# Eight blocks of a routed expert layer rewritten as one block that works position by position

## The chip, the cores and the metric

The kernel runs on one core of a Trainium2 chip, as one program of many blocks. The metric is the device time of one execution in microseconds (us); the lower the better. Engines: PE (TensorE, matrix products), DVE (VectorE), ACT (ScalarE), POOL (GpSimd, which also issues the indirect transfers), SP (SyncE, which issues the other transfers). Each engine takes its instructions in order.

## What is computed

The reference is a stack of seven layers on `x` of shape (4, 1024, 128), f32. Two of them, called m0 and m1 in the kernel, are the same function with the same weights; the change touches only these two:

```python
ln1 = _layernorm(hidden_states, ln1_weight, ln1_bias)
qkv = jnp.einsum('sbh,oh->sbo', ln1, qkv_weight)     # 16 query heads, 4 key and value heads of 8 channels
scores = jnp.einsum('qbhd,kbhd->bhqk', q, k) * scale # over the FIRST axis: 4 positions, causal
attn = jax.nn.softmax(scores, axis=-1)
hidden_after_attn = hidden_states + proj_out
ln2 = _layernorm(hidden_after_attn, ln2_weight, ln2_bias).reshape(-1, H_)
logits = ln2 @ router_weight.T                       # 16 experts, the best 2 of each token
pos = (jnp.cumsum(onehot, axis=0) * onehot).sum(-1) - 1
keep = pos < cap                                     # 640 places per expert
buf = buf.at[exp_idx, pos_c].add(ln2[tok] * keep[:, None].astype(dtype))
h1 = jax.nn.gelu(jnp.einsum('ech,efh->ecf', buf, moe_w1))
h2 = jnp.einsum('ecf,ehf->ech', h1, moe_w2)
return hidden_after_attn + moe_out.reshape(S_, B_, H_)
```

The first axis of `x` (4 entries) is the axis that this attention runs over, so a position has 1024 tokens, that is 8 tiles of 128 tokens, and position s sees positions 0 to s. An expert's place for a token is the count of earlier choices of that expert, over all tokens in order.

## The kernel before

`xs` holds the stream on chip: 128 partitions (tokens of a tile) by 32 tiles by 128 channels. `attention_and_experts` (L1656) runs the layer as blocks one behind the other; a block ends when all its engines have ended.

1. `layernorm_twice` (L312): statistics of 8 chunks of four tiles on DVE, the root on ACT, the normalised rows for the residual on POOL (L416, into `zt`), the rows for attention on DVE and ACT into a ring, turned by PE (L407) and copied by ACT into `hT` (channels on partitions).
2. `token_products` (L1687) with 192 columns: queries, keys and values, tokens on partitions; DVE copies them out (L1733).
3. `across_batches` (L1737): attention on DVE alone, each step waiting for the last. Spread keys over four query heads (L1765), product (L1773) and sum over 8 channels (L1774) for each of the 10 pairs of positions, maxima and shifts (L1778, L1779), one exponential on ACT (L1801), sums, reciprocals (L1785), and weighted sums of values (L1788 to L1795).
4. `project_tokens` (L1805): DVE stages four tiles, PE turns them (L1846), ACT copies (L1863), PE multiplies (L1852), DVE adds into `zt` (L1834).
5. `layernorm` (L148) of `zt`: statistics (L211, L215), ring, turns, a POOL copy of the ring into `z` (L309), and at its end DVE adds `zt` to `xs` (L243).
6. `route` (L1866): `token_products` with 16 columns for the logits; then DVE finds the best 2 of 16 (L1916, L1918), builds 0/1 marks, PE turns them to have experts on partitions, DVE runs one sum along all 4096 tokens (L1935), PE turns that back, and DVE computes gates, places and slots (down to L1952).
7. `dispatch` (L1979): POOL issues 64 indirect transfers (L1991), two for each tile, that write the rows of `z` to the slots of `buf` in memory, and waits for all.
8. `experts` (L2053): SP loads the rows of one expert after the other (L2100), PE, ACT and DVE compute, POOL writes the results back by indirect transfers (L2233).

The order inside a block is written out per engine, with semaphores between the engines:

```python
            pool.wait_ge(k.zeroed, 16 * FILLED)
            for t in range(NT):
                for n in range(2):
                    pool.indirect_dma_start(buf, bass.IndirectOffsetOnAxis(ap=slot[:, n, t:t + 1], axis=0),
                                            z[:, t, :], None).then_inc(s_sc, 16)
            pool.wait_ge(s_sc, before + 16 * 2 * NT)
```

Of the kernel before, what the change touches and what calls it, by code (L numbers as in the profile page):

```python
# [1655 lines left out]
def attention_and_experts(nc, k, tag, ins, scr, xs, finish):  # L1656


    p = lambda n: ins["L1_ffn_" + n]
    with ExitStack() as outer:  # L1660
        co = Ctx(nc, outer, tag)
        zt = co.sb("zt", [P, NT, P])
        hT = co.sb("hT", [P, N])
        layernorm_twice(nc, k, tag + "a", xs, zt, linear_view(hT), p("ln1_weight"), p("ln1_bias"))
        with ExitStack() as mid:
            cm = Ctx(nc, mid, tag + "q")
            q = cm.sb("q", [P, NT, P])
            kv = cm.sb("kv", [P, NT, 64])
            kx = cm.sb("kx", [P, NT, P])
            token_products(nc, k, tag + "qkv", hT, k.ins["qkv_T"], 192, [(q, 0, P), (kv, P, 64)])  # L1670
            across_batches(nc, k, tag + "x", q, kv, kx)
            project_tokens(nc, k, tag + "o", q, k.ins["proj_T"], zt)
        z = co.sb("z", [P, NT, ROW])
        layernorm(nc, k, tag + "c", zt, zdst=z[:, :, 0:P], hT=linear_view(hT), gain=p("ln2_weight"), bias=p("ln2_bias"), add_to=xs)
        gate = co.sb("gate", [P, 2, NT])
        slot = co.sb("slot", [P, 2, NT], U32)
        route(nc, k, tag + "r", hT, gate, slot, z)
        dispatch(nc, k, tag + "d", z, slot, scr.bufs[k.gp.uses])
        experts(nc, k, tag + "e", p("ln2_weight"), p("ln2_bias"), scr.bufs[k.gp.uses], scr.back)
# [7 lines left out]
def token_products(nc, k, tag, hT, w_dram, F, dsts):  # L1687

    W = 256 if F > 128 else F
    with ExitStack() as st:  # L1690
        c = Ctx(nc, st, tag)
        w = c.sb("w", [P, F])
        ring = c.sb("ring", [P, 2, CH])
        prod = c.ps("prod", [P, 2, 2, CH])
        s_ld, s_h, s_mm, s_cp = (c.sem(n) for n in ("loaded", "staged", "products", "copied"))
        ND = len(dsts)
        block = st.enter_context(nc.Block())

        @block.sync
        def _(sp):  # L1700
            sp.dma_start(w[:], w_dram).then_inc(s_ld, 16)

        @block.scalar
        def _(act):
            act.sem_inc(s_mm, 2)
            with act.Fori(0, NC // 2) as i:
                for g in range(2):

                    act.wait_ge(s_mm, 2 * i + g + 1)
                    act.activation(ring[:, g, :], hT[:, ds(i * 2 * CH + g * CH, CH)], ACT.Copy).then_inc(s_h, 1)  # L1710

        @block.tensor
        def _(pe):
            pe.wait_ge(s_ld, 16)
            with pe.Fori(0, NC // 2) as i:
                for g in range(2):
                    pe.wait_ge(s_h, 2 * i + g + 1)
                    pe.wait_ge(s_cp, 2 * ND * (2 * i + g + 1))
                    for t in range(4):
                        last = pe.matmul(prod[:, g, t // 2, (t % 2) * W:(t % 2) * W + F], ring[:, g, t * P:(t + 1) * P],  # L1720
                                         w[:], start=True, stop=True)
                    last.then_inc(s_mm, 1)

        @block.vector
        def _(dve):
            dve.sem_inc(s_cp, 4 * ND)
            with dve.Fori(0, NC // 2) as i:
                for g in range(2):
                    dve.wait_ge(s_mm, 2 * i + g + 3)
                    for half in range(2):  # L1730
                        src = prod[:, g, half, 0:2 * W].rearrange("p (t f) -> p t f", t=2)
                        for dst, lo, n in dsts:
                            dve.tensor_scalar(dst[:, ds(8 * i + 4 * g + 2 * half, 2), :], src[:, :, lo:lo + n],  # L1733
                                              1.0, None, ALU.mult).then_inc(s_cp, 1)


def across_batches(nc, k, tag, q, kv, kx):  # L1737


    I = QT  # L1740
    R = I * 16
    with ExitStack() as st:
        c = Ctx(nc, st, tag)
        sc = c.sb("sc", [P, 10, R])
        prod = c.sb("prod", [P, 2, R * 8])
        acc = c.sb("acc", [P, R * 8])
        m = c.sb("m", [P, 4, R])
        s_dve, s_exp = c.sem("dve_steps"), c.sem("exp")
        block = st.enter_context(nc.Block())
        at = lambda s: s * (s + 1) // 2  # L1750

        @block.vector
        def _(dve):
            steps = [0]

            def step(ins):

                steps[0] += 1
                ins.then_inc(s_dve, 1)
                dve.wait_ge(s_dve, steps[0])  # L1760

            def spread(first):

                for r in range(4):
                    step(dve.tensor_copy(kx[:].rearrange("p i (h r d) -> p (i h) r d", h=4, r=4)[:, :, r, :],  # L1765
                                         kv[:, :, first:first + 32].rearrange("p i (h d) -> p i h d", d=8)))

            spread(0)
            qv = lambda s: q[:, s * I:(s + 1) * I, :].rearrange("p i n -> p (i n)")
            kxv = lambda s: kx[:, s * I:(s + 1) * I, :].rearrange("p i n -> p (i n)")  # L1770
            for s in range(4):
                for j in range(s + 1):
                    step(dve.tensor_tensor(prod[:, j % 2, :], qv(s), kxv(j), ALU.mult))  # L1773
                    step(dve.tensor_reduce(sc[:, at(s) + j, :], prod[:, j % 2, :].rearrange("p (r d) -> p r d", d=8),  # L1774
                                           AX, ALU.add))
            for s in range(4):
                rows = sc[:, at(s):at(s) + s + 1, :]
                step(dve.tensor_reduce(m[:, s, :], rows.rearrange("p s r -> p r s"), AX, ALU.max))  # L1778
                step(dve.tensor_tensor(rows, rows, m[:, s:s + 1, :].broadcast_to([P, s + 1, R]), ALU.subtract))  # L1779
            spread(32)  # L1780
            dve.wait_ge(s_exp, 1)
            for s in range(4):
                rows = sc[:, at(s):at(s) + s + 1, :]
                step(dve.tensor_reduce(m[:, s, :], rows.rearrange("p s r -> p r s"), AX, ALU.add))
            step(dve.reciprocal(m[:], m[:]))  # L1785
            for s in range(4):
                rows = sc[:, at(s):at(s) + s + 1, :]
                step(dve.tensor_tensor(rows, rows, m[:, s:s + 1, :].broadcast_to([P, s + 1, R]), ALU.mult))  # L1788
                for j in range(s + 1):
                    pj = sc[:, at(s) + j, :].unsqueeze(2).broadcast_to([P, R, 8])  # L1790
                    dst = qv(s) if j == 0 else prod[:, 0, :]
                    step(dve.tensor_tensor(dst.rearrange("p (r d) -> p r d", d=8),
                                           kxv(j).rearrange("p (r d) -> p r d", d=8), pj, ALU.mult))
                    if j > 0:
                        step(dve.tensor_tensor(qv(s), qv(s), prod[:, 0, :], ALU.add))  # L1795

        @block.scalar
        def _(act):

            act.wait_ge(s_dve, 36)  # L1800
            act.activation(sc[:].rearrange("p s r -> p (s r)"), sc[:].rearrange("p s r -> p (s r)"), ACT.Exp,  # L1801
                           scale=float(8 ** -0.5)).then_inc(s_exp, 1)


def project_tokens(nc, k, tag, a, w_dram, zt):  # L1805

    with ExitStack() as st:
        c = Ctx(nc, st, tag)
        w = c.sb("w", [P, P])
        ring = c.sb("ring", [P, 2, 4, P])  # L1810
        aT = c.sb("aT", [P, 2, CH])
        turned = c.ps("turned", [P, 2, CH])
        y = c.ps("y", [P, 2, CH])
        s_ld, s_r, s_t, s_c, s_y, s_x = (c.sem(n) for n in ("loaded", "staged", "turned", "copied", "products", "added"))
        block = st.enter_context(nc.Block())

        @block.sync
        def _(sp):
            sp.dma_start(w[:], w_dram).then_inc(s_ld, 16)

        @block.vector
        def _(dve):
            dve.sem_inc(s_t, 2)
            dve.sem_inc(s_x, 2)
# [731 lines left out]
```

## Time and profile before

| what | value |
|---|---|
| median of three runs | 3432.92 us (3427.03 to 3433.7) |
| the profiled execution, its own time | 3423.41 us |
| its span, first to last instruction | 3421.7 us |
| PE busy | 2292.8 us, 67% of the span |
| DVE busy | 1867.1 us, 55% |
| ACT busy | 1233.5 us, 36% |
| POOL busy | 397.4 us, 12% |
| mean granted PE clock | 0.825 of 2.4 GHz |

Busy times of engines overlap, so they don't add up to the span. The granted clock of PE has two levels, 0.5 (1.2 GHz) and 1.0 (2.4 GHz); a mean between them says for which share of a stretch each was granted. In rows of instructions, "x8" merges eight of a kind, and a time in brackets is the idle time before them and what ended it. An f32 product of PE shows as two instructions.

### The profile page before, as it was taken

How to read it: one execution, taken by the hardware profiler on the slowest of the kernel's cores; microseconds unless marked ns; L12 is line 12 of the kernel's file. 1: busy time of each engine (PE TensorE's matmuls, PEld its weight loads, DVE VectorE, ACT ScalarE, POOL GpSimd, SP SyncE). 2: the span in 40 equal slices, each digit the busy share in tenths (PEclk: the TensorE clock that was granted, in tenths of full speed). 3: DMA queues.
4: the chain of work that ended last, by engine and by line, in shares of the span. 5: the costliest groups of instructions: out<-in, count | busy, mean ns of one | idle time of the engine just before them, and what ended most of it. 6: DMA issues, size and time to landing. Idle time of an engine off the chain costs nothing. (4 is left out here: it accounts for less than half of the span.)

```text
span 3421.7 us, 48691 instructions
## 1 busy us (share of the span) xinstructions
PE 2292.8 (67%) x13288; PEld 1205.3 (35%) x13288; DVE 1867.1 (55%) x5632; ACT 1233.5 (36%) x1975; POOL 397.4 (12%) x448
## 2 busy tenths in 40 slices
PE   3569999999473287669999999976140737614073
PEld 1124343443251165324344344425130525413052
DVE  4666666665437862656556565635860135586013
ACT  2315454555245444524444444432030313303031
POOL 0100000000020000000000000002016440201644
PEclk9869999999786588779999999987565868856586
DMA  3263534340110002521212112112001430000144
GB/s 114 87 124 61 98 61 98 61 99 15 43 53 3 3 5 69 146 84 42 63 39 59 46 47 58 46 52 79 1 0 48 129 96 3 2 1 1 46 121 130
DMA packets 169432, 199.33 MB, mean 58 GB/s; under 512 B 27936, under 2 KB 109472, under 8 KB 169120
## 3 DMA queue, kind: packets, MB, share of 16 engines
q1 hardware_dynamic: 151552, 173.52, 20.2%
q0 software_dynamic: 9216, 19.02, 1.7%
q10 hardware_dynamic: 8448, 4.20, 0.4%
q8 instruction: 100, 1.64, 0.2%
q14 instruction: 116, 0.95, 0.1%
HBM read 126.89 MB, written 69.76 MB: 57 GB/s over the span
## 5 line engine op out<-in xcount | busy, mean ns | idle before, releaser
L810 ACT ACTIVATE at_probs<-at_score 128x1024 f32<-128x1024 f32 (+7 forms) x1024 | 653.7, 650 | 869.7 <-PE at_score L735 535.0
L835 DVE CUSTOM_DVE_ANT_0 at_masked<-at_mx,g_maskw 128x512 bf16<-128x512 f32 (+3 forms) x1024 | 482.8, 486 | 180.7 <-PE at_mx L701 176.5
L701 PE MATMUL at_mx<-at_K,at_Q 96*128 96x512 bf16 (+7 forms) x1536 | 465.2, 343 | 119.6 <-DVE at_mpart L835 39.5
L733 PE MATMUL at_score<-at_Q,at_K 96*128 96x512 bf16 (+7 forms) x1536 | 503.7, 332 | 24.7 <-issue 14.3
L735 PE MATMUL at_score<-at_Q,at_K 98*128 98x512 bf16 (+7 forms) x1536 | 506.8, 330 | 0.0
L831 DVE TENSOR_REDUCE at_mpart<-at_mx 128x1 f32<-128x512 f32 x512 | 353.5, 690 | 259.4 <-PE at_mx L701 240.3
L755 PE MATMUL at_outp<-at_probs,at_vop 128*32 128x512 f32 (+6 forms) x3072 | 445.4, 497 | 0.0
L701 PEld LDWEIGHTS at_mx<-at_K,at_Q 120*128 120x128 bf16 (+1 forms) x1536 | 148.2, 98 | 440.7 <-DVE at_mpart L835 197.7
L733 PEld LDWEIGHTS at_score<-at_Q,at_K 120*128 120x128 bf16 (+1 forms) x1536 | 149.6, 97 | 334.6 <-issue 178.3
L738 PE MATMUL at_score<-g_maskkq,g_identb 128*128 128x128 bf16 x1024 | 225.3, 220 | 0.0
L925 POOL MEMSET n_spread<- 16x128 f32 (+1 forms) x2 | 0.7, 354 | 1536.6 <-POOLq L536 1536.6
L755 PEld LDWEIGHTS at_outp<-at_probs,at_vop 128*32 128x32 f32 (+1 forms) x3072 | 125.1, 122 | 108.5 <-issue 61.5
L735 PEld LDWEIGHTS at_score<-at_Q,at_K 122*128 122x128 bf16 (+1 forms) x1536 | 151.1, 98 | 21.9 <-issue 1.7
L1991 POOL DMA_INDIRECT buf<-m_z,m_slot x128 | 122.9, 960 | 114.5 <-PEq L1981 76.1
L738 PEld LDWEIGHTS at_score<-g_maskkq,g_identb 128*128 128x128 bf16 x1024 | 101.7, 99 | 52.0 <-issue 3.1
L893 DVE COPY at_osb<-at_outp 128x1024 f32<-128x1024 f32 x48 | 58.8, 1224 | 77.6 <-PE at_outp L755 77.6
L835 DVE DVE_READ_ACCUMULATOR2_ANT at_mpart<- 128x1 f32 x1024 | 85.1, 83 | 0.3
L2233 POOL DMA_INDIRECT back<-m1e_ye,m1e_target x80 | 76.6, 958 | 55.6 <-DVE m1e_ye L2224 32.5
L2233 POOL DMA_INDIRECT back<-m0e_ye,m0e_target x80 | 76.6, 958 | 54.4 <-DVE m0e_ye L2224 31.3
L2155 PE MATMUL m1e_turned<-g_ident,m1e_xe 128*128 128x128 f32 x80 | 12.5, 292 | 98.4 <-DMA m1e_xe<-buf 98.4
L2155 PE MATMUL m0e_turned<-g_ident,m0e_xe 128*128 128x128 f32 x80 | 12.0, 283 | 98.3 <-DMA m0e_xe<-buf 98.3
L1495 PE MATMUL wkv_out<-wkv_wo,wkv_y 128*128 128x128 f32 x64 | 15.0, 429 | 90.8 <-DVE b_zt L1474 54.2
(470 smaller groups left out, 3375.2 us busy)
## 6 DMA issues: line engine op xcount, KB each, us to landing
at_Q<-q SPq DMA_DIRECT2D x192, 128.0 KB, 2.8
at_Q<-qr SPq DMA_DIRECT2D x72, 256.0 KB, 7.0
at_K<-kr SPq DMA_DIRECT2D x72, 256.0 KB, 8.6
q<-p_pieces SPq DMA_DIRECT2D x40, 384.0 KB, 3.2
at_K<-k SPq DMA_DIRECT2D x168, 64.0 KB, 2.4
buf<-g_zeros SPq DMA_DIRECT2D x32, 325.0 KB, 4.9
o<-at_osb SPq DMA_DIRECT2D x64, 128.0 KB
n_oc<-o SPq DMA_DIRECT2D x8, 1024.0 KB, 4.9
```

The lines of the kernel that those rows point to most:

```text
L701: pe.matmul(bank[:, 0:hi - lo], Q0[0:R, g % 4, j, qt * P:(qt + 1) * P], K0[0:R, g % 4, j % KG, lo:hi], start=True, stop=True).then_inc(s_m ...
L733: pe.matmul(bank, K0[0:R0, g % 4, j % KG, kb * P:(kb + 1) * P], Q0[0:R0, g % 4, j, lo:hi], start=True, stop=False)
L735: last = pe.matmul(bank, K1[0:R1, g % 2, j % KG, kb * P:(kb + 1) * P], Q1[0:R1, g % 2, j, lo:hi], start=False, stop=not diag)
L738: last = pe.matmul(bank[:, 0:P], k.identb[:], k.maskkq[:], start=False, stop=True)
L755: last = pe.matmul(outp[M * j:M * (j + 1), half, lo - half * CH:CH], vop[:, g % 2, kb, j % VG, :], probs[:, kb % 2, j, lo:hi], start=(kb = ...
L810: act.activation(probs[:, kb % 2, j, kb * P:T], src, ACT.Exp, scale=cf.scale).then_inc(s_exp, 1)
L831: dve.reduce_max(mpart[:, part, j, qt:qt + 1], mx[:, u % 2, 0:w], AX).then_inc(s_mxf, 1)
L835: dve.tensor_tensor_reduce(masked[:, u % 2, 0:w], mx[:, u % 2, 0:w], k.maskw[:, CH - w:CH], 1.0, NEG, ALU.add, ALU.max, mpart[:, part, j, ...
L893: dve.tensor_copy(osb[:, g % 2, :], outp[:].rearrange("p h t -> p (h t)")).then_inc(s_oev, 1)
L1991: pool.indirect_dma_start(buf, bass.IndirectOffsetOnAxis(ap=slot[:, n, t:t + 1], axis=0), z[:, t, :], None).then_inc(s_sc, 16)
L2155: last = pe.transpose(turned[:, t * P:(t + 1) * P], xe[:, g, t, 0:P], k.ident[:])
L2233: pool.indirect_dma_start(back, bass.IndirectOffsetOnAxis(ap=target[:, e, t:t + 1], axis=0), ye[:, e % YR, t, :], None).then_inc(s_o[e % Y ...
```

## The change

The first seven blocks become one, `mix_and_dispatch`. Attention works with channels on partitions: queries, keys and values are products with the weights stationary, the keys' and values' weights loaded with each head repeated four times (eight transfers in pieces of 8 values). The product of query and key is one DVE step of 1024 columns; a product on PE with a 0/1 matrix (`sel`) sums the 8 channels of each head; another 0/1 matrix (`spread`) spreads the probabilities back over channels; DVE weighs the values, and PE multiplies by the output weights, summing over positions. Places come from products with 0/1 matrices (`upto`, `ones`) instead of turns and a running sum. The work is split by position (8 tiles), each engine has a written order, and POOL dispatches a position when its slots are there. The add of `zt` to `xs` moves to the start of DVE's work in `experts`.

```diff
-        layernorm_twice(nc, k, tag + "a", xs, zt, linear_view(hT), p("ln1_weight"), p("ln1_bias"))
-            token_products(nc, k, tag + "qkv", hT, k.ins["qkv_T"], 192, [(q, 0, P), (kv, P, 64)])
-            across_batches(nc, k, tag + "x", q, kv, kx)
-            project_tokens(nc, k, tag + "o", q, k.ins["proj_T"], zt)
-        layernorm(nc, k, tag + "c", zt, zdst=z[:, :, 0:P], hT=linear_view(hT), gain=p("ln2_weight"), bias=p("ln2_bias"), add_to=xs)
-        route(nc, k, tag + "r", hT, gate, slot, z)
-        dispatch(nc, k, tag + "d", z, slot, scr.bufs[k.gp.uses])
+            mix_and_dispatch(nc, k, Ctx(nc, mid, tag + "x"), p, xs, zt, gate, scr.bufs[k.gp.uses])
+        experts(nc, k, tag + "e", p("ln2_weight"), p("ln2_bias"), scr.bufs[k.gp.uses], scr.back, xs, zt)
...
+        sp.dma_start(w[:, 0, :], k.ins["qkv_T"][:, 0:P]).then_inc(s_w, 16)
+        for n in range(2):
+            for r in range(4):
+                sp.dma_start(w[:, 1 + n, :].rearrange("p (h r d) -> p h r d", h=4, r=4)[:, :, r, :],
+                             k.ins["qkv_T"][:, P + 32 * n:P + 32 * n + 32].rearrange("p (h d) -> p h d", d=8)).then_inc(s_w, 16)
...
+        for s in range(S):
+            pool.wait_ge(s_fza, 4 * s + 4)
+            pool.wait_ge(s_h, H_STEPS * (s + 1))
+            for t in range(TS * s, TS * (s + 1)):
+                for n in range(2):
+                    pool.indirect_dma_start(buf, bass.IndirectOffsetOnAxis(ap=slot[:, n, t:t + 1], axis=0),
+                                            z[:, t, :], None).then_inc(s_out, 16)
...
+        def products(s):
+            dve.wait_ge(s_freed, FILLED_AT[f"K{s}b"])
+            if s > 1:
+                dve.wait_ge(s_sc, s - 1)
+            for j in range(s + 1):
+                dve.tensor_tensor(prod[:, j, :], q[:, s % 2, :], kx[:, j, :], ALU.mult).then_inc(s_m, 1)
...
+        def weigh(s):
+            dve.wait_ge(s_freed, FILLED_AT[f"V{s}b"])
+            for b in range(TS):
+                u = TS * (s - 1) + b
+                dve.wait_ge(s_ex, u + 1)
+                if u >= 3:
+                    dve.wait_ge(s_pj, u + 6)
+                dve.tensor_tensor(wv[:, u % 3, 0:s + 1, :], vx[:, 0:s + 1, b * P:(b + 1) * P], ex[:, b % 2, 0:s + 1, :],
+                                  ALU.mult).then_inc(s_wv, 1)
...
+        dve.wait_ge(s_ag, 4 * NC)
+        residual(0)
+        products(1)
+        normalise_again(0)
+        shift_scores(1)
+        products(2)
+        probabilities(1)
+        weigh(1)
+        dve.wait_ge(s_made, 11)
+        choose(0)
+        shift_scores(2)
+        residual(1)
+        assign(0)
+        probabilities(2)
+        normalise_again(1)
+        products(3)
+        weigh(2)
+        choose(1)
+        shift_scores(3)
+        residual(2)
+        assign(1)
+        probabilities(3)
+        normalise_again(2)
+        weigh(3)
+        choose(2)
+        residual(3)
+        assign(2)
+        normalise_again(3)
+        choose(3)
+        assign(3)
...
+        def scores(s):
+            pe.wait_ge(s_m, PRODUCTS_BY[s])
+            if s > 1:
+                pe.wait_ge(s_s1, 2 * s - 2)
+            for b in range(TS):
+                last = pe.matmul(sc[:, 0:s + 1, :], sel[:, (7 - b) * 16:(7 - b) * 16 + P], prod[:, 0:s + 1, b * P:(b + 1) * P],
+                                 start=(b == 0), stop=(b == TS - 1))
+            last.then_inc(s_sc, 1)
...
+        def values(s):
+            pe.wait_ge(s_s2, 3 * s)
+            spread_probs(s, 0)
+            for b in range(TS):
+                if b + 1 < TS:
+                    spread_probs(s, b + 1)
+                out_block(s, b)
...
+        pe.wait_ge(s_w, 16 * 11)
+        turn(0)
+        turn(1)
+        turn(2)
+        project("V", 0)
+        turn(3)
+        project("K", 0)
+        turn(4)
+        out_first()
+        turn(5)
+        project("Q", 1)
+        project("K", 1)
+        turn(6)
+        project("V", 1)
+        turn(7)
+        pe.wait_ge(s_made, 13)
+        scores(1)
+        turn_again(0)
+        project("Q", 2)
+        project("K", 2)
+        route(0)
+        scores(2)
+        values(1)
+        project("V", 2)
+        places(0)
+        project("Q", 3)
+        project("K", 3)
+        turn_again(1)
+        values(2)
+        route(1)
+        scores(3)
+        project("V", 3)
+        places(1)
+        turn_again(2)
+        values(3)
+        route(2)
+        places(2)
+        turn_again(3)
+        route(3)
+        places(3)
...
+            dve.tensor_tensor(xs[:], xs[:], zt[:], ALU.add).then_inc(s_add, 1)
             homes(0)
```

All products before PE's output, and the output itself, stay f32. `turn`, `project`, `turn_again` share two PSUM banks (`bank`), which ACT frees by copying them out in a fixed order; `out_block(s, b)` is s + 1 products of 128 columns, `spread_probs(s, b)` one product of 128 (s + 1) columns. `choose(s)` is eight maxima, eight index lookups and six steps; `assign(s)` fifteen steps that end with the slots of position s.

## Rows read from the trace of the kernel before

**Rows 1.** Busy us by stretch: length, PE, PEld, DVE, ACT, POOL, PEclk, DMA, GB/s.
```profile
2356.70:2385.90 29.20, 8.69 (x32) 5.72 (x32) 18.38 (x112) 15.21 (x33) 25.45 (x32) 0.53 0.01 1
...
2403.50:2468.60 65.10, 0.00 (x0) 0.00 (x0) 61.53 (x61) 2.55 (x2) 0.00 (x0) 0.52 0.00 0
2468.60:2492.40 23.80, 15.07 (x96) 13.21 (x96) 8.28 (x16) 4.45 (x8) 0.00 (x0) 0.81 0.01 3
2492.40:2573.40 81.00, 32.52 (x160) 26.88 (x160) 52.75 (x242) 26.53 (x51) 9.00 (x11) 0.54 0.00 1
2573.40:2661.16 87.76, 0.00 (x0) 0.00 (x0) 0.00 (x0) 0.00 (x0) 61.50 (x64) 0.50 0.15 49
2961.05:3262.74 301.69, 68.03 (x352) 56.68 (x352) 150.26 (x463) 53.51 (x102) 95.81 (x107) 0.57 0.05 15
```

**Rows 2.** Timeline, m0: first and last dispatch, and the experts' first transfer.
```profile
2573.43 1.20 POOL L1991 DMA_INDIRECT buf<-m_z,m_slot  x1 [38.44 <-PEq L1981]
...
2653.17 0.96 POOL L1991 DMA_INDIRECT buf<-m_z,m_slot  x1 [0.30 <-issue]
2661.16 0.33 SPq L2089 DMA_DIRECT2D m0e_gb<-in_L_ffn_ln_weight  x1
```

**Rows 3.** Timeline, m0: DVE's steps of the attention.
```profile
2406.49 1.23 DVE L1773 TENSOR_TENSOR m0x_prod<-m0q_q,m0q_kx 128x1024 f32<-128x1024 f32 x1
...
2434.40 1.02 DVE L1778 TENSOR_REDUCE m0x_m<-m0x_sc 128x128 f32<-128x512 f32 x1
2435.45 0.69 DVE L1779 TENSOR_TENSOR m0x_sc<-m0x_sc,m0x_m 128x512 f32<-128x512 f32 x1
...
2442.92 3.35 DVE L1785 RECIPROCAL m0x_m<-m0x_m 128x512 f32<-128x512 f32 x1
```

**Rows 4.** Timeline, m0: DVE's steps of the second norm and of routing.
```profile
2492.57 0.87 DVE L211 BATCH_NORM_STATS2 m0c_stats<-m_zt 128x6 f32<-128x128 f32 x4 [0.42 <-PEq L1807]
2493.59 0.38 DVE L215 BATCH_NORM_AGGREGATE m0c_mv<-m0c_stats 128x2 f32<-128x6 f32 x4
...
2534.29 2.54 DVE L1916 MAX8 m0rs_top<-m0r_logits 128x8 f32<-128x16 f32 x32 [0.33 <-PEq L1690]
...
2570.55 0.23 DVE L1945 TENSOR_TENSOR m_gate<-m_gate,m0rs_keep 128x64 f32<-128x64 f32 x1
```

**Rows 5.** Timeline, m0: ACT's table load and one copy of 512 columns.
```profile
2358.35 1.28 ACT L376 ACT_TABLE_LOAD   x1 [74.70 <-DVE m0a_std L349]
...
2472.87 0.60 ACT L1863 ACTIVATE m0o_aT<-m0o_turned 128x512 f32<-128x512 f32 x1 [32.51 <-PE m0o_turned L1846]
```

**Rows 6.** Timeline, m0: PE's f32 products (two instructions each).
```profile
2479.93 2.05 PE L1852 MATMUL m0o_y<-m0o_w,m0o_aT 128*128 128x128 f32 x16 [0.33 <-ACT m0o_aT L1863]
...
2519.64 13.83 PE L1720 MATMUL m0rl_prod<-m0rl_w,m0rl_ring 128*128 128x16 f32 x64 [5.38 <-DMA m0rl_w<-in_router_T]
...
2668.05 2.04 PE L2164 MATMUL m0e_pre<-m0e_xT,m0e_w 128*128 128x512 f32 x2 [1.08 <-issue]
2669.89 0.64 PE L2165 MATMUL m0e_pre<-m0e_xT,m0e_w 128*128 128x128 f32 x2
...
2682.69 1.02 PE L2164 MATMUL m0e_pre<-m0e_xT,m0e_w 128*128 128x512 f32 x2
2683.55 0.38 PE L2165 MATMUL m0e_pre<-m0e_xT,m0e_w 128*128 128x128 f32 x2
```

**Rows 7.** DMA issues (count, KB each, median us to landing).
```profile
m0e_xe<-buf SPq DMA_DIRECT2D x16, 325.0 KB, 3.3
...
m0rl_w<-in_router_T SPq DMA_DIRECT2D x1, 8.0 KB, 1.7
```

**Rows 8.** Timeline, m0: two POOL copies, and DVE's add beside the last.
```profile
2511.83 0.61 POOL L309 COPY m_z<-m0c_ring 128x512 f32 x1 [1.62 <-ACT m0c_ring L271]
...
2512.44 4.41 DVE L243 TENSOR_TENSOR g_xs<-g_xs,m_zt 128x4096 f32<-128x4096 f32 x1
...
2513.26 4.06 POOL L309 COPY m_z<-m0c_ring 128x512 f32 x1 [0.82 <-ACT m0c_ring L271]
```

More of the change, by code:

```diff
@@ L1661, in attention_and_experts @@
         co = Ctx(nc, outer, tag)
+        gate = co.sb("gate", [P, 2, NT])
         zt = co.sb("zt", [P, NT, P])
[L1663 to L1664 removed]
         with ExitStack() as mid:
[L1666 to L1669, printed above, removed]
[L1670 to L1679 removed]
+            mix_and_dispatch(nc, k, Ctx(nc, mid, tag + "x"), p, xs, zt, gate, scr.bufs[k.gp.uses])
+        experts(nc, k, tag + "e", p("ln2_weight"), p("ln2_bias"), scr.bufs[k.gp.uses], scr.back, xs, zt)
         with ExitStack() as st:
@@ L1682, in attention_and_experts @@
         k.gp.uses += 1
[L1687 to L1734, printed above, removed]
@@ L1737, in across_batches @@
[L1737 to L1802, printed above, removed]
@@ L1805, in project_tokens @@
[L1805 to L1824, printed above, removed]
-            with dve.Fori(0, NC // 2) as i:
-                for g in range(2):
-                    dve.wait_ge(s_t, 2 * i + g + 1)
-                    dve.tensor_scalar(ring[:, g, :, :], a[:, ds(8 * i + 4 * g, 4), :], 1.0, None,
-                                      ALU.mult).then_inc(s_r, 1)
-                for g in range(2):
-                    dve.wait_ge(s_y, 2 * i + g + 3)
-                    zv = zt[:, ds(8 * i + 4 * g, 4), :]
-                    dve.tensor_tensor(zv, zv, y[:, g, :].rearrange("p (t n) -> p t n", t=4), ALU.add).then_inc(s_x, 1)
-        @block.tensor
-        def _(pe):
-            pe.sem_inc(s_c, 2)
-            pe.wait_ge(s_ld, 16)
-            with pe.Fori(0, NC // 2) as i:
-                for g in range(2):
-                    pe.wait_ge(s_r, 2 * i + g + 1)
-                    pe.wait_ge(s_c, 2 * i + g + 1)
-                    for t in range(4):
-                        last = pe.transpose(turned[:, g, t * P:(t + 1) * P], ring[:, g, t, :], k.ident[:])
-                    last.then_inc(s_t, 1)
-                for g in range(2):
-                    pe.wait_ge(s_c, 2 * i + g + 3)
-                    pe.wait_ge(s_x, 2 * i + g + 1)
-                    for t in range(4):
-                        last = pe.matmul(y[:, g, t * P:(t + 1) * P], aT[:, g, t * P:(t + 1) * P], w[:], start=True, stop=True)
-                    last.then_inc(s_y, 1)
-        @block.scalar
-        def _(act):
-            act.sem_inc(s_y, 2)
-            with act.Fori(0, NC // 2) as i:
-                for g in range(2):
-                    act.wait_ge(s_t, 2 * i + g + 3)
-                    act.wait_ge(s_y, 2 * i + g + 1)
-                    act.activation(aT[:, g, :], turned[:, g, :], ACT.Copy).then_inc(s_c, 1)
@@ L1979, in dispatch @@
-def dispatch(nc, k, tag, z, slot, buf):
-    with ExitStack() as st:
-        s_sc, before = k.gp.scattered, 16 * 2 * NT * k.gp.uses
-        block = st.enter_context(nc.Block())
-        @block.gpsimd
-        def _(pool):
-            pool.wait_ge(k.zeroed, 16 * FILLED)
-            for t in range(NT):
+S = NB
+TS = NT // S
+SUBS = ["TA0", "TA1", "TA2", "V0a", "V0b", "TA3", "K0a", "K0b", "TA4", "TA5", "Q1a", "Q1b", "K1a", "K1b", "TA6", "V1a",
+        "V1b", "TA7", "TF0a", "TF0b", "Q2a", "Q2b", "K2a", "K2b", "V2a", "V2b", "Q3a", "Q3b", "K3a", "K3b", "TF1a", "TF1b",
+        "V3a", "V3b", "TF2a", "TF2b", "TF3a", "TF3b"]
@@ L2050, in _, with experts @@
             sp.wait_ge(stored, 16 * NC)
-def experts(nc, k, tag, gain, bias, buf, back):
+def experts(nc, k, tag, gain, bias, buf, back, xs, zt):
     CT, YR = CAP // P, k.gp.DEPTH
```

495 lines of the change are left out of this document (395 added, 100 removed).

## The prediction

> **What bounds the kernel now.** I read the stage windows first. The eight stages of a routed layer are eight blocks, one behind the other; the first layer takes 2661.16 - 2356.70 = 304.5 us from its first instruction to the first transfer of the experts, the second 301.7 us [rows 1, 2]. No engine is full: in 301.7 us DVE works 150.3, POOL 95.8, PE 68.0, ACT 53.5 [rows 1]. What the reader should see is that the busy engine changes from row to row. The first norm ends with POOL (25.45 of 29.2 us); attention is DVE alone (61.5 of 65.1); the dispatch is 87.8 us in which only POOL moves [rows 1]. Within the dispatch, 64 indirect transfers start (2653.17 - 2573.43)/63 = 1.266 us apart, and 8.0 us pass from the start of the last to the next block [rows 2]. The page's chain of waits holds only the last instructions and says nothing here. So the two layers' 606 us are a sum of stages, each with its own bound, and the change lays them beside each other.
>
> **What the change removes.** All eight blocks and their boundaries. Of the work itself: DVE's ten reductions over 8 channels, eight copies that spread keys and values, the running sum; PE's 32 + 64 turns around the output projection and the places. The 4.4 us residual add moves to the start of the experts, where DVE has nothing until the first expert rows land; there it costs nothing, and if that cover were gone, 4.4 us a layer.
>
> **What it adds.** Prices first. On DVE a 1024-column product is 1.23 us, a maximum over 512 columns 1.02, an elementwise step on 512 columns 0.69, a reciprocal of 512 columns 3.35, so some 0.95 for 128 [rows 3]. Statistics of four tiles are 0.87 + 0.38 us, 32 maxima 2.54, a step on 64 columns 0.23 [rows 4]. With these one position costs DVE: residual and statistics 2 x 0.69 + 2 x 1.33 = 4.1 (1.33 with the small step that follows); choosing experts 3.5 (eight maxima, eight lookups, six steps); assigning places 3.5 (twelve steps of about 0.2 and three of 0.4). Attention on DVE is 9 products (11), shifts and probabilities (10), 24 weighings of 0.42 to 0.69 (13.4). With the first norm (18.4) and the second (6.3) DVE has 104 us, against 150 before. ACT has 56 us by its own rows, against 53.5; it now changes between the square root's and the exponential's table eight times instead of four, 1.28 us each [rows 5].
>
> PE gets what DVE loses, in f32. A 512-column product takes 1.84 us at 1.2 GHz (2668.05 to 2669.89) and 0.86 at 2.4; eight 128-column products take 2.05 at 2.4; 32 routing products 13.83 [rows 6]. Projections are 22 of 512 columns, sums of scores (256 + 384 + 512) x 8 columns = 18 of 512, spreads of probabilities 18 more; 80 output products of 128 columns. That is 58 x 0.86 + 10 x 2.05 + turns 9 + routing 14 + places 4 = 97 us at 2.4 GHz, 178 at 1.2. Before it was 68.0. Which level is granted matters: in the output projection, PE busy 15.07 of 23.8 us, the mean was 0.81; in the other rows of m0 it is near 0.5 [rows 1]. I take 2.4 GHz inside dense stretches and add 2 or 3 us for each cold start.
>
> **The path through the new block**, in us from its start. In-order queues make it zigzag.
> - Weights: PE waits for all eleven transfers, eight of them in 512 pieces of 32 bytes. No row shows such pieces. Small loads land in 1.7 us, an expert's 640 pieces of 520 bytes in 3.3 [rows 7]. If all overlap: 15 issues of some 0.35 us [rows 2] and one landing, 7 us. If nothing overlaps: 8 x 3.3, about 26. I take (3.3 - 1.7) x 512/640 = 1.3 us each behind five issues: 2 + 8 x 1.3 + 1.7 = 14.
> - Norm and projections of 8 chunks: ACT per chunk (15.21 - 1.28)/8 = 1.74, and ten copies of 0.60 [rows 1, 5], 20 us, two chunks partly done while the weights load. It hands to PE and back with two banks for all products: 26 (32 if PE stays at 1.2 GHz). At 40.
> - Second norm of position 0, its turn, queries and keys of position 2: 9. At 49.
> - Products of position 2 (3.7); its scores on PE (5.1 + 3 cold); values of position 1, a spread and two outputs per block, 8 x (0.43 + 0.51) = 7.5, DVE waiting inside. At 68.
> - DVE: choose 0, shift 2 (1.2), residual 1, assign 0: 12.3. At 80.5 POOL may dispatch position 0.
> - DVE 2.1 + 1.6 + 4.9; values of position 2: 8 x 1.41 + 3 = 14.3. At 103.
> - Route 1 (3.5 + 0.6 copy), scores 3 (6.9 + 2, choose 1 beneath), shift 1.7, residual 2, assign 1: at 126 dispatch 1. Probabilities 2.7, norm and turn 4.1, values 3: 8 x 1.88 + 4. At 151.5.
> - Route 2 (4.1), choose 2, residual 3, assign 2: at 167 dispatch 2. Position 3 follows some 16 us later, at 183, before POOL has issued position 2 (16 x 1.266 = 20.2), so POOL is now the bound.
> - Dispatch 2 and 3: 32 x 1.266 = 40.5, then the tail, 8.0 from the last start. At **214**.
>
> POOL's earlier work is hidden: its constants, the 25.45 us of normalised rows [rows 1], which end near 33, and dispatches 0 and 1, which have over 20 us of slack each.
>
> **The sum.** 304.5 - 214 = 90.5 and 301.7 - 214 = 87.7: 178 us less. The profiled execution took 3423.4 us (span 3421.7), which gives 3245; the median of the runs shown, 3432.9, is 9.5 us above it, so I forecast 3255.
>
> One row speaks against an overlap of POOL with DVE: a copy of four tiles, usually 0.61 us, took 4.06 beside DVE's 4.41 us add, and ended with it [rows 8]. The Trainium skill, "SBUF — State Buffer", section "Who interferes with whom", has it as an exclusive lock: a DVE instruction with two SBUF inputs holds off a GpSimd instruction that reads SBUF, and DVE in its two-port modes holds off descriptor writing too. The trace agrees for the copy; no row shows it for an indirect transfer. By the rule the last dispatches would wait behind up to 4 us of DVE's steps, and the forecast would be 3263; dispatches 0 and 1 have slack.
>
> **Rivals.**
> - *TensorE stays at 1.2 GHz* because the zigzag leaves gaps, as it did through routing (0.54 over 81 us [rows 1]). Path terms that grow: first phase 6, queries and keys 3, scores 3 + 6, values 8 + 9 + 13: about 47. Block 261; 304.5 - 261 + 301.7 - 261 = 84 less: 3349 on the median's scale.
> - *Weights land early and the clock holds*: 214 - 6 - 11 of cold starts = 197, 212 less: 3221.
> - *It does not do what it says*: the dispatch is held until all positions are placed (POOL is in order, and a held instruction holds all 64). 183 + 64 x 1.266 + 6.7 = 271: 64 less, 3369. Against it: each position has its own wait, counted in DVE's order.
> - *Slower: the queues do not overlap.* In the output projection, where PE, ACT and DVE already hand four-tile groups round, 15.07 + 8.28 + 4.45 = 27.8 us of work took 23.8, only 1.17 at a time [rows 1]. At that ratio and 1.2 GHz, (178 + 104 + 56)/1.17 = 289, plus weights 14 and the tail 48: 351, 96 us more in all: 3529. It decides from PE work of (304.5 - 62) x 1.17 - 160 = 124 us on, between its 97 and 178. Against it: the positions have independent work, and orders are written to interleave it.
>
> **How the numbers follow.** Forecast 0.62; clock low 0.16; all well 0.10; dispatch held 0.05; no overlap 0.05; 0.02 for a cancellation within 0.2%, about what a measurement of this kernel can tell from no change. Range: down past 3221 by the hand-offs I rounded up, to 3205; up to the low clock, 3350. Outside are the held dispatch, no overlap and the edges, some 0.15. Faster 0.93, same 0.02, slower 0.05.
>
> **What would show it.** First PE turn 14 us into the block; POOL's indirect transfers in groups of 16, with gaps before the second and third and none before the fourth; the last group 1.266 us apart; granted clock near 1.0 inside values and scores; block length 214. A first dispatch after 110, or a clock of 0.5 in the values of position 3, proves me wrong; so does a gap before the fourth group, since then the chain of position 3 and not POOL ends the block.

## The result, and the profile after

| what | before | after |
|---|---|---|
| median of the runs | 3432.03 us | 3190.48 us (3188.49 to 3197.12) |
| ratio, 95% interval | | 0.930 (0.9285 to 0.9319) |
| span of the profiled execution | 3421.7 us | 3188.6 us |
| block of the first layer, m0, to the experts' first transfer | 304.5 us | 183.9 us |
| block of the second layer, m1 | 301.7 us | 185.2 us |

The kernel is faster by 241.5 us, and the forecast was 178. The median lies 64.5 us below the forecast and 14.5 below the low end of the range: the direction was right and the size was not. The two blocks are shorter by 120.6 + 116.5 = 237.1 us, and the span by 233.1; the other 4.0 lie ahead of the first block, which begins at 2360.7 instead of 2356.7 us. So the whole question is why the block is 184 us long and not 214.

First the stage windows of m0 of the changed kernel, which answer to [rows 1] (same columns: length, then busy us of PE, PEld, DVE, ACT and POOL, the granted clock, DMA share, GB/s; the last line is the whole block):

```profile
2360.69:2369.60 8.91, 0.00 (x0) 0.00 (x0) 8.43 (x49) 3.66 (x8) 8.71 (x18) 0.66 0.35 32
2369.60:2391.60 22.00, 19.76 (x73) 11.17 (x74) 17.06 (x84) 16.29 (x36) 22.00 (x27) 0.83 0.01 1
...
2436.10:2446.40 10.30, 9.71 (x62) 7.95 (x63) 4.33 (x9) 0.00 (x0) 7.86 (x9) 1.00 0.14 45
2446.40:2455.10 8.70, 8.70 (x34) 4.87 (x33) 3.12 (x30) 0.28 (x1) 5.58 (x6) 1.00 0.16 54
...
2463.50:2468.50 5.00, 1.74 (x8) 1.75 (x9) 3.10 (x9) 2.18 (x5) 4.08 (x4) 0.50 0.12 40
2468.50:2484.90 16.40, 16.40 (x84) 11.34 (x82) 5.51 (x8) 1.02 (x2) 11.82 (x13) 0.87 0.16 54
...
2511.00:2544.60 33.60, 0.00 (x0) 0.00 (x0) 0.00 (x0) 0.00 (x0) 20.16 (x21) 0.50 0.14 44
2360.69:2544.60 183.91, 101.01 (x464) 67.67 (x464) 94.70 (x436) 53.07 (x101) 98.72 (x109) 0.76 0.09 25
```

Busy times were forecast closely: PE 101 (97 at 2.4 GHz), DVE 95 (104), ACT 53 (56). In the values of position 2 (from their first weighing on), in routing 1 with the scores of position 3, and in the values of position 3 the clock was 1.00, 1.00 and 0.87. What was wrong is how these times lie beside each other. The timeline of POOL's dispatch, with the experts' first transfer, which answers to [rows 2]:

```profile
2429.18 1.20 POOL L1795 DMA_INDIRECT buf<-m0x_z,m0x_slot  x1 [36.03 <-DVE m0x_slot L1934]
...
2463.51 0.96 POOL L1795 DMA_INDIRECT buf<-m0x_z,m0x_slot  x1 [10.01 <-DVE m0x_slot L1934]
...
2497.22 0.96 POOL L1795 DMA_INDIRECT buf<-m0x_z,m0x_slot  x1 [13.25 <-DVE m0x_slot L1934]
...
2517.53 0.96 POOL L1795 DMA_INDIRECT buf<-m0x_z,m0x_slot  x1 [0.31 <-issue]
...
2536.50 0.96 POOL L1795 DMA_INDIRECT buf<-m0x_z,m0x_slot  x1 [0.31 <-issue]
2544.60 0.33 SPq L2319 DMA_DIRECT2D m0e_gb<-in_L_ffn_ln_weight  x1
```

Groups begin at 2429.18, 2463.51, 2497.22 and 2517.53, that is 68.5, 102.8, 136.5 and 156.8 us into the block. There are gaps before the second and third group and none before the fourth, as forecast. From the third group on everything is as forecast: 32 transfers and the tail (from the start of the last transfer to the experts) take 2544.60 - 2497.22 = 47.4 us, where the forecast had 47. All 30 us are missing ahead of the third group. The add of `zt` to `xs` took 4.43 us at the start of the experts and ended 0.1 us after PE began on the first expert's rows: hidden, as forecast.

### The profile page after: what moved, and what is told of

It reads as the page before. It is cut to its first block and busy times, and to the rows that moved or that the text cites. A ratio compares the mean times of both kernels' runs of the same rounds, so it can differ in the third digit from the quotient of the medians.

```text
span 3188.6 us, 48135 instructions
## 1 busy us (share of the span) xinstructions
PE 2362.7 (74%) x13512; PEld 1228.0 (39%) x13512; DVE 1765.6 (55%) x5580; ACT 1234.0 (39%) x1973; POOL 403.9 (13%) x452
## 5 line engine op out<-in xcount | busy, mean ns | idle before, releaser
L701 PE MATMUL at_mx<-at_K,at_Q 96*128 96x512 bf16 (+7 forms) x1536 | 466.5, 344 | 117.1 <-DVE at_mpart L835 39.4
L683 POOL MEMSET at_K<- 2x8192 bf16 (+1 forms) x2 | 8.7, 4360 | 569.7 <-POOLq L1022 569.7
L1795 POOL DMA_INDIRECT buf<-m1x_z,m1x_slot x64 | 66.6, 1041 | 78.6 <-DVE m1x_slot L1934 60.3
L1795 POOL DMA_INDIRECT buf<-m0x_z,m0x_slot x64 | 66.5, 1038 | 77.9 <-DVE m0x_slot L1934 59.6
```

Source lines behind the costliest of these rows:

```text
L701: pe.matmul(bank[:, 0:hi - lo], Q0[0:R, g % 4, j, qt * P:(qt + 1) * P], K0[0:R, g % 4, j % KG, lo:hi], start=True, stop=True).then_inc(s_m ...
```

## Experiments

Blocks are given as m0 / m1, from each profile; the changed kernel has 183.9 / 185.2. Every kernel but e1 and e2 moves the total by 1.5% or less, so the block lengths say more than the totals. The intervals of e3 to e6 overlap that of the changed kernel: what is read from these four rests on the two blocks of one profile each.

**e1, the dispatch held.** One more wait ahead of POOL's loop:

```diff
         pool.wait_ge(k.zeroed, 16 * FILLED)
+        pool.wait_ge(s_h, H_STEPS * S)
         for s in range(S):
```

> POOL waits for the slots of all four positions before the first transfer; all work is still done. Theory (the block ends one dispatch of what is left after the last wait): the last slots are written 150.2 us into the block in the changed kernel; 0.7 us later the first of 64 transfers starts, the last 63 x 1.265 = 79.7 us after it, and 8.1 us pass to the experts: block 238.7 instead of 183.9, 54.8 more in each layer, 3190 + 110 = 3300 us. Rival: the transfers running beside the work slow that work down, so that without them the slots are ready sooner: block shorter than 235, total under 3292.

Measured: block 238.6 / 237.7, total 3302.06 us. First and last transfer, and the next block:

```profile
2512.45 1.20 POOL L1796 DMA_INDIRECT buf<-m0x_z,m0x_slot  x1 [118.28 <-DVE m0x_slot L1935]
...
2592.20 0.95 POOL L1796 DMA_INDIRECT buf<-m0x_z,m0x_slot  x1 [0.30 <-issue]
...
2600.18 0.33 SPq L2320 DMA_DIRECT2D m0e_gb<-in_L_ffn_ln_weight  x1
```

The theory held to 0.1 us in m0 and to 1.0 in m1. In m0 the slots of position 3 stand at 149.8 us into the block with and without transfers beside the work (m1: 150.8 with, 149.0 without), so the transfers cost the other engines nothing in m0 and at most 1.8 us in m1. Laying the dispatch under the work is worth 54.7 / 52.5 us of each block.

**e2, one position after the other.** The written orders of DVE, ACT and PE, and the order in which the two PSUM banks are filled, go position by position (DVE's shown):

```diff
         residual(0)
-        products(1)
         normalise_again(0)
-        shift_scores(1)
...
+        choose(0)
+        assign(0)
+        for s in range(1, S):
+            products(s)
+            shift_scores(s)
+            probabilities(s)
+            weigh(s)
+            residual(s)
+            normalise_again(s)
+            choose(s)
+            assign(s)
```

> The same work, but position by position: no engine begins a position's attention before the places of the position before are given. Dispatch stays as it is. Theory (laying positions beside each other hides work): from the durations in the changed kernel's trace a position takes about 36, 48 and 56 us alone, dispatches 0 to 3 start near 45, 81, 129 and 185 us, and the block ends 185 + 20 + 8 = 213 us in, 29 more than 183.9: 3190 + 58 = 3248 us. Rival (the order hides nothing, PE and DVE only take turns anyway, and the gain is the early dispatch alone): block 180 to 188, total 3183 to 3198.

Measured: block 217.1 / 219.4, total 3266.23 us. First transfers of the four positions, and PE's scores of position 3:

```profile
2412.96 1.23 POOL L1795 DMA_INDIRECT buf<-m0x_z,m0x_slot  x1 [15.55 <-DVE m0x_slot L1934]
...
2450.97 0.95 POOL L1795 DMA_INDIRECT buf<-m0x_z,m0x_slot  x1 [17.84 <-DVE m0x_slot L1934]
...
2499.72 0.96 POOL L1795 DMA_INDIRECT buf<-m0x_z,m0x_slot  x1 [27.52 <-DVE m0x_slot L1934]
...
2557.00 0.95 POOL L1795 DMA_INDIRECT buf<-m0x_z,m0x_slot  x1 [36.40 <-DVE m0x_slot L1934]
```

```profile
2507.09 10.04 PE L2099 MATMUL m0x_sc<-m0x_prod,m0x_sel 128*128 128x512 f32 x16 [3.61 <-DVE m0x_prod L1828]
```

Interleaving positions is worth 33 / 34 us of a block. That is 4 us more than the theory, and 2.9 of them stand in the last row: PE had fallen to 1.2 GHz for a part of them (mean clock 0.71, against 1.00 in the changed kernel), and the scores took 10.04 us against 7.11. Position 0, with nothing ahead of it, is dispatched 46 us into the block instead of 68.5, and that buys nothing: position 3 sets the end.

**e3, twice the small pieces.** The second set of loads goes into a spare part of `w`; PE waits for 19 transfers instead of 11.

```diff
-        for n in range(2):
+        for n in (0, 1, 2, 3):
...
-        pe.wait_ge(s_w, 16 * 11)
+        pe.wait_ge(s_w, 16 * 19)
```

> The eight transfers in pieces of 32 bytes are issued twice (the second time into a spare buffer), and PE waits for all 19. Theory (the pieces of different transfers land beside each other, a transfer costs its issue, 8 in 4.28 us): PE's first turn 8.9 + 4.3 = 13.2 us into the block, and everything behind it as much later: block 188.2, total 3190 + 2 x 4.3 = 3199. Rival, the term of the prediction (1.3 us for each, one behind the other): first turn at 19.3, block 194.3, total 3211. Second rival (the weights are not on the path, ACT's queue is): block 184, total 3190.

Measured: block 187.8 / 188.3, total 3199.67 us. SP's issues, and PE's first turn (this block begins at 2367.26):

```profile
2369.57 8.71 SPq L1752 DMA_DIRECT2D m0x_w<-in_qkv_T  x16
```

```profile
2380.81 1.97 PE L2106 MATMUL m0x_bank<-g_ident,m0x_ring 128*128 128x128 f32 x8 [15.80 <-DMA m0x_wr<-in_router_T]
```

The first turn comes 13.55 us into the block, 4.6 later than in the changed kernel: 0.58 us for each transfer, little more than its issue (8.71/16 = 0.54). The prediction's 1.3 us each, one behind the other, falls.

**e4, the residual add beside the dispatch.** The add leaves the experts and stands behind DVE's last slots.

```diff
         assign(3)
+        dve.wait_ge(s_zt, NC)
+        dve.wait_ge(s_ra, 2 * NC)
+        dve.wait_ge(s_ya, 2 * S)
+        dve.tensor_tensor(xs[:], xs[:], zt[:], ALU.add).then_inc(s_ya, 1)
...
-            dve.tensor_tensor(xs[:], xs[:], zt[:], ALU.add).then_inc(s_add, 1)
```

> DVE adds zt to xs right after the last slots, while POOL still issues transfers and DVE has nothing else, instead of at the start of the experts. Theory (one transfer of the first dispatch took 5.01 us instead of 0.96 beside DVE's 4.63 us of products with two operands in SBUF: such a step holds POOL's transfer up): one transfer near the end of the third dispatch takes 4 us more, POOL bounds the block, block 188, total 3190 + 8 = 3198; at the start of the experts nothing is won, since the first rows landed 0.1 us before the add ended there. Rival (the long transfer had another cause, such as its place as the third of the program): all transfers 0.96, block 184, total 3190.

Measured: block 187.5 / 188.6, total 3200.90 us. The add and the transfer beside it:

```profile
2517.36 0.96 POOL L1795 DMA_INDIRECT buf<-m0x_z,m0x_slot  x1 [0.30 <-issue]
...
2518.01 4.42 DVE L1974 TENSOR_TENSOR g_xs<-g_xs,m_zt 128x4096 f32<-128x4096 f32 x1
2518.62 4.64 POOL L1795 DMA_INDIRECT buf<-m0x_z,m0x_slot  x1 [0.30 <-DVE m0x_slot L1934]
```

The transfer took 4.64 us instead of 0.96 and the block grew by 3.6 / 3.3. DVE's idle time was not a free place for this step. The changed kernel shows the same in its first dispatch, beside the products of position 3; while DVE weighs values, with one operand in PSUM, transfers are not longer:

```profile
2431.54 4.63 DVE L1828 TENSOR_TENSOR m0x_prod<-m0x_q,m0x_kx 128x1024 f32<-128x1024 f32 x4
2432.00 5.01 POOL L1795 DMA_INDIRECT buf<-m0x_z,m0x_slot  x1 [0.30 <-issue]
...
2438.31 0.56 DVE L1855 TENSOR_TENSOR m0x_wv<-m0x_vx,m0x_ex 128x384 f32<-128x384 f32 x1 [1.21 <-PE m0x_ex L2135]
2438.58 0.96 POOL L1795 DMA_INDIRECT buf<-m0x_z,m0x_slot  x1 [0.30 <-issue]
```

In e1, where DVE is idle during the dispatch, no transfer took over 1.20 us.

**e5, first turns ahead of the weights.**

```diff
-        pe.wait_ge(s_w, 16 * 11)
         turn(0)
         turn(1)
         turn(2)
+        pe.wait_ge(s_w, 16 * 11)
```

> PE no longer waits for the weights before its first turns (which need none) but before its first projection. Theory (what ends the first phase is the wait for the weights, 8.9 us, while the first normalised tiles are ready 5.2 us into the block): the first turn comes at 5.3 us, all behind it some 3 us sooner, block 181, total 3190 - 6 = 3184. Rival (ACT, DVE or POOL set the pace of the first phase and the wait is hidden): first projection sooner, but the end of the phase unmoved within 1 us, block 183 to 184, total 3188 to 3190.

Measured: first turn 5.35 / 5.24 us into the block, block 182.1 / 183.2, total 3185.11 us. Between the two: 3.6 us sooner at the first turn, 1.8 / 2.0 at the end. In the changed kernel ACT waited for PE here; now it waits for DVE's statistics between chunks (0.59 and 0.64 us, rows of `m0x_std`).

**e6, PE kept busy.** `fillers(n, w)` is n products of the 0/1 matrix `ones` with itself, into PSUM, once w weighings are done. It stands ahead of six waits of PE, for example

```diff
         places(1)
+        fillers(130, 16)
         turn_again(2)
```

> Where PE idles for long (before its first turn, before the scores of position 2, before the turns of positions 1, 2 and 3 and the places of position 2) it multiplies a constant 0/1 matrix with itself 24 to 170 times, into PSUM that nobody reads then; the rest is unchanged. Theory (the cold starts still cost: first turns and projections some 2 us, scores of position 2 1.8, first spreads of positions 2 and 3 2.3 and 2.6): granted clock 1.0 in these stretches, third dispatch 8 us sooner, block 176, total 3190 - 16 = 3174. Rival (the products at 1.2 GHz are hidden beside other engines, or the added products stand in the way of the real ones): block 183 or more, total 3188 or more.

Measured: block 180.9 / 179.4, total 3183.92 us. Scores of position 2 and routing of position 3; the changed kernel's rows stand below them:

```profile
2409.23 5.43 PE L2133 MATMUL m0x_sc<-m0x_prod,m0x_sel 128*128 128x384 f32 x16 [1.18 <-DVE m0x_prod L1828]
...
2503.09 3.60 PE L2177 MATMUL m0x_small<-m0x_wr,m0x_hT 128*128 128x16 f32 x16 [0.95 <-ACT m0x_hT L2019]
```

```profile
2403.70 7.12 PE L2127 MATMUL m0x_sc<-m0x_prod,m0x_sel 128*128 128x384 f32 x16 [2.53 <-DVE m0x_prod L1828]
...
2500.67 3.60 PE L2171 MATMUL m0x_small<-m0x_wr,m0x_hT 128*128 128x16 f32 x16 [0.87 <-ACT m0x_hT L2019]
```

Half of the theory: the added products won 3.0 / 5.9 us of a block, not 8. (A cold start is a stretch of work that begins at 1.2 GHz.) The scores of position 2 won 1.7 us, at clock 1.00 throughout; the routing of position 3 stayed at 1.2 GHz (0.50), with waits of 1.71 us ahead of the turn before it and of 0.95 us ahead of itself. What all cold starts cost together is therefore not shown.

**e7, position 2's routing ahead of position 3's values.**

```diff
         turn_again(2)
-        values(3)
+        pe.wait_ge(s_s2, 9)
+        spread_probs(3, 0)
         route(2)
+        spread_probs(3, 1)
         places(2)
+        values(3, 2)
...
-        weigh(3)
         choose(2)
-        residual(3)
+        weigh(3, range(2))
         assign(2)
+        weigh(3, range(2, TS))
+        residual(3)
```

> Position 2's routing product, choice, places and slots are moved ahead of most of the values of position 3: PE runs it between the first spreads, DVE puts two weighings between choosing and assigning. Theory (POOL bounds the end; the third dispatch could start as soon as the second is issued, 123.5 us in, but its slots wait behind 16 us of position 3's values): no gap ahead of the third dispatch, slots of position 3 at some 148 us, fourth dispatch near 148.5, block 175, total 3190 - 18 = 3172. Rival (the work of position 2 put ahead makes position 3 later by as much, and that now ends the block): third dispatch sooner, but slots of position 3 at 157 us or later, block 184 or more, total 3190 or more.

`values(3, 2)` leaves out the two spreads that were already done.

Measured: block 178.0 / 179.0, total 3178.29 us. The third and fourth group's first transfers (the third group follows the second without a gap):

```profile
2486.99 0.96 POOL L1795 DMA_INDIRECT buf<-m0x_z,m0x_slot  x1 [0.30 <-issue]
...
2514.33 0.96 POOL L1795 DMA_INDIRECT buf<-m0x_z,m0x_slot  x1 [7.37 <-DVE m0x_slot L1934]
```

The gap before the third group is gone and one of 7.37 us stands before the fourth: the end moved from POOL's queue to position 3's slots, which came at 150.1 us as before (148 was expected). The 6 us won are about the slack that position 3 had: in the changed kernel its slots stood at 149.8 us, and its transfers began at 156.8.

**e8, e9 and e10, the orders rewritten.** What the windows show of idle engines is filled: `choose(0)` runs while PE sums the scores of position 2, `assign(0)` and three products of position 3 stand between weighings, `residual(2)` runs beneath the scores of position 3, and PE projects values in its waits. DVE's new order, from the probabilities of position 1 on:

```diff
         probabilities(1)
-        weigh(1)
         dve.wait_ge(s_made, 11)
         choose(0)
+        weigh(1, range(3))
+        assign(0)
+        weigh(1, range(3, TS))
         shift_scores(2)
         residual(1)
-        assign(0)
         probabilities(2)
         normalise_again(1)
-        products(3)
-        weigh(2)
+        products(3, range(1))
+        weigh(2, range(2))
+        for n in range(3):
+            products(3, [n + 1])
+            weigh(2, range(2 * n + 2, 2 * n + 4))
         choose(1)
+        residual(2)
         shift_scores(3)
-        residual(2)
         assign(1)
...
```

> Orders alone, the work is unchanged: e5's wait, e7's routing of position 2, and three more moves: choose 0 into DVE's wait for the scores of position 2, assign 0 and three products of position 3 between weighings, residual 2 beneath the scores of position 3, half of residual 3 ahead of its last weighing; values of positions 2 and 3 are projected where PE idled. Theory (the block ends 27 us after the slots of position 3, and their chain still holds waits of DVE for PE that other steps can fill: 2 + 3.2 + 1.5 + 3 + 3.4 + 1 us): slots of position 3 at 136 us against 150 in e7, dispatches near 57, 90, 112 and 137 us, block 164, total 3190 - 40 = 3150. Rival (PE goes cold in the changed gaps and gives back what the order wins): slots at 143 or later, block 170 or more, total 3162 or more.

e9 and e10 add `fillers` to e8; from e9 to e10, on PE:

```diff
-        pe.wait_ge(s_made, 5)
-        fillers(30, 0)
         turn(0)
...
-        fillers(110, 16)
+        fillers(130, 16)
         turn_again(2)
+        fillers(10, 16)
         route(2)
```

> e8 with products of a constant 0/1 matrix in PE's waits before the first turn, the turns of positions 1, 2 and 3, and routing 3. Theory (in e6 such products were worth 3 and 6 us of block; the same holds here): granted clock near 1.0 in routing of positions 2 and 3, block 4 us shorter than e8's, total 8 less. Rival (the gaps are now short enough, or the clock falls in spite of the added products, as before routing 3 in e6): block within 1.5 us of e8's.

> e9 without the 30 constant products ahead of the first turn, which in the second layer held that turn up from 5.3 to 6.8 us, and with 20 more of them ahead of the turn of position 2 and 10 between that turn and its routing, where PE still fell to 1.2 GHz in the second layer (3.59 us of routing). Theory (both cost the chain): first turn 5.3 us in both layers, routing of position 2 under 2.8 us in both, blocks 159 to 162, total 3148 - 5 = 3143. Rival (the clock of that routing does not follow the added products): blocks near e9's, 161 and 164.5, total 3146 to 3148.

| | block m0 / m1 | slots of position 3 | total, ratio to before |
|---|---|---|---|
| e8 | 166.2 / 166.6 | 138.3 / 138.6 | 3157.62, 0.9202 (0.9185 to 0.9218) |
| e9 | 160.9 / 166.1 | 132.9 / 137.8 | 3148.13, 0.9171 (0.9156 to 0.9187) |
| e10 | 160.4 / 160.9 | 132.5 / 132.9 | 3147.92, 0.9173 (0.9159 to 0.9187) |

e8 won 12 us of a block over e7, where 14 were expected. In e9 the added products helped m0 only; in m1 those at the block's start held the first turn up to 6.8 us and the routing of position 2 stayed at 3.59 us. Without the first and with more of the others, e10 has that routing at 1.96 us in both layers, and both blocks 5.7 us below e8's. Its total is no lower than e9's, and the intervals are nearly the same: its profiled span is shorter, 3140.7 against 3149.6 us, but the profiled execution of e10 took 3142.72 us, below its median, and that of e9 3151.34, above its own. That e10 is faster than e9 is not shown. Both kernels beat the changed one by 42 us, and the intervals do not touch its own.

## Why the prediction missed, step by step

The mechanism held: the positions overlap, and POOL's transfers end the block. The step that failed is the sum of the path to the third dispatch, priced at 167 us and measured at 136.5. Its terms were too long: cold starts and routing on PE, the weights, and small steps on DVE and ACT that were added up end to end.

The prediction's path beside the trace of m0 (us from the block's start; m1 is within 1.3 us of it):

| step ends | predicted | measured | this step's share |
|---|---|---|---|
| weights, first turn | 14 | 8.9 | -5.1 |
| norm and projections | 40 | 30.9 | -4.0 |
| second norm 0, Q2 and K2 | 49 | 39.4 | -0.5 |
| products 2, scores 2, values 1 | 68 | 57.1 | -1.3 |
| dispatch 0 | 80.5 | 68.5 | -1.1 |
| values 2 | 103 | 85.7 | -5.3 |
| dispatch 1 | 126 | 102.8 | -5.9 |
| values 3 | 151.5 | 124.3 | -4.0 |
| dispatch 2 | 167 | 136.5 | -3.3 |
| block | 214 | 183.9 | +0.4 |

- **Right:** the bound at the end. e1 shows the law (last slots, transfers 1.265 us apart, 8.1 of tail) to 0.1 us in m0, and e7 shows the next bound, position 3's slots. DVE's work moved to PE, and PE kept 2.4 GHz in most of its dense stretches. The prediction's last line reads 32 x 1.266 + 8.0, which would be 48.5 us; since the tail counts from the start of the last transfer, 31 distances belong there, and with them (47.2) its 214 follows.
- **Weights, 5.1 us too long.** The transfers overlap (e3). Nor does the whole of it matter: e5 gets half of what it takes away.
- **PE's small terms, the largest part, some 12 of the 30 us.** The prediction added 2 to 4 us of cold start at each of scores 2, values 2, scores 3 and values 3, some 12 in all. The trace has 1.7 at scores 2 (7.12 against 5.43 in e6) and 2.4 at values 3 (16.4 us, against 8 x 1.75 = 14.0 by the distance of its later weighings, 2476.09 to 2477.84). Scores 3 had none: their 7.11 us ran at clock 1.00. At values 2 the cold spreads (2.37 us from 2433.47 on, mean clock 0.61) ran beneath DVE's products, which ended at 2436.17. Routing was priced from a row at 0.54 of the clock [rows 1, 6], 3.5 + 0.6 us; at 2.4 GHz it took 1.86, and the scores behind routing 1 do not wait for its copy:

```profile
2433.47 2.37 PE L2135 MATMUL m0x_ex<-m0x_e,m0x_spread 128*128 128x384 f32 x4
...
2446.27 1.86 PE L2171 MATMUL m0x_small<-m0x_wr,m0x_hT 128*128 128x16 f32 x16
2447.97 7.11 PE L2127 MATMUL m0x_sc<-m0x_prod,m0x_sel 128*128 128x512 f32 x16
...
2476.09 0.69 DVE L1855 TENSOR_TENSOR m0x_wv<-m0x_vx,m0x_ex 128x512 f32<-128x512 f32 x1 [1.06 <-PE m0x_ex L2135]
...
2477.84 0.69 DVE L1855 TENSOR_TENSOR m0x_wv<-m0x_vx,m0x_ex 128x512 f32<-128x512 f32 x1 [1.06 <-PE m0x_ex L2135]
```

- **DVE's steps overlap.** Durations were summed as if a step began where the last ended. Two 512-column adds take 1.27 us, not 2 x 0.69, and eight aggregates 0.63, not 0.76 [rows 3, 4], so a residual took 3.5 us instead of 4.1 (2421.94 to 2425.43), and assigning 2.7 instead of 3.5. Both stand on the path three times:

```profile
2421.94 1.27 DVE L1863 TENSOR_TENSOR m_zt<-m_zt,m0x_y 128x512 f32<-128x512 f32 x2
2423.13 1.64 DVE L1866 BATCH_NORM_STATS2 m0x_stats<-m_zt 128x6 f32<-128x128 f32 x8
2424.68 0.63 DVE L1869 BATCH_NORM_AGGREGATE m0x_mv<-m0x_stats 128x2 f32<-128x6 f32 x8
```

The Trainium skill, "Perfetto Trace Analysis", section "Optimizing Scalar/DVE Operations", says the same of the profiled duration: about half of an instruction's fixed overhead overlaps with the next one. The rows agree in kind, with some 0.1 us for each step.

- **Norm and projections, 4.0 us.** ACT's 20 us measured 18.7 (19.95 with the table load, which the 20 did not hold), and 2.4 of these lay ahead of the first turn: 16.3 us were busy in the 22.0 behind it. The prediction named that head start and did not take it off. The 6 us allowed for hand-offs between ACT and PE were 5.7.
- **The range.** The conditions of the second rival came true (weights early, clock mostly held), and its block of 197 us was still 13 too long, since it took those two terms off and left the others as they were. Nine of the ten steps of the chain came out below their price, so their errors added up; the low end should have taken a low price for each.
- **Other rivals.** A clock of 1.2 GHz throughout did not come (0.76 over the block, idle stretches among it). The held dispatch is e1: right as a mechanism and priced 3369 by the same long path, where it measured 3302. That the queues don't overlap is excluded: PE, DVE and ACT did 101 + 95 + 53 us of work in the 150 ahead of the last slots, and e2 shows 33 us of a block hidden by the order alone.
- **The exclusive lock.** No row before showed it for an indirect transfer. Now several do: 5.01 us, 5.34 (the same place in m1), 4.64 and 4.65 (e4) instead of 0.96, each beside DVE steps that read two operands from SBUF; each of these transfers ended 0.8 us after the last such step. How long a transfer is held is not the same everywhere: beside a row of such products in e2 it was 0.96 to 1.97 us, since some transfers got through between two products, and beside single products in e8 to e10 up to 2.03. Why none got through in the changed kernel is open. The prediction put the cost of this rule at the last dispatches; there DVE's steps took 1.3 us and less, and the end lost nothing. The long transfer fell into the first dispatch, which ended 10 us before the second began. The Trainium skill, "SBUF — State Buffer", section "Who interferes with whom", says that a DVE instruction with two SBUF inputs contends with a GpSimd instruction that reads SBUF; these runs agree for transfers whose slots are read from SBUF.

What stays open besides: how far the remaining waits between PE and DVE could be shortened. In e9's m0, 109 us of PE (added products among them) and 95 of DVE still lie in 161. What the first projections would take at 2.4 GHz was not measured: in e6 and e9 they stayed at 1.2 GHz in spite of the products added ahead of the first turn (1.85 and 1.92 us each, against 1.10 later).

## What to carry to other kernels

When stages are laid beside each other, find the queue that ends the block, and the slack of each part against it, before ordering anything: here a dispatch of position 0 that came 22 us sooner was worth nothing (e2), while earlier slots of position 2 (e7) and then of position 3 (e8) shortened the block. A chain summed from isolated durations came out too long here in nine steps of ten; give the range's low end a sum in which every term has its own lower end. Beside indirect transfers DVE's idle time was not free for a step that reads two operands from SBUF (e4), and steps with one operand in PSUM left the transfers at 0.96 us.
